# Who makes the low parts of the weights: GpSimd and VectorE together, or VectorE alone

## The edit

All low parts are made by VectorE. The semaphore of GpSimd's low parts goes away, and GpSimd keeps the rotary sums, the normalisations and the sums with the mask.

```diff
-def gpsimd_splits(c):
-    expert = c - INDEX["gu", 0]
-    return c > LEAD and (c % 3 == 1 if expert < 0 else c % 2 == 1 or expert in (2, 3, 4))
...
-DVE_LOW = [sum(1 if gpsimd_splits(i) else 2 for i in range(c + 1)) for c in range(NCHUNK)]
-POOL_LOW = [sum(gpsimd_splits(i) for i in range(c + 1)) for c in range(NCHUNK)]
+LOW_DONE = [HALVES * (c + 1) for c in range(NCHUNK)]
...
             if c >= RAW:
-                sp.wait_ge(dve_low, DVE_LOW[c - RAW])
-                if POOL_LOW[c - RAW]:
-                    sp.wait_ge(pool_low, POOL_LOW[c - RAW])
+                sp.wait_ge(dve_low, LOW_DONE[c - RAW])
...
         def low(c, which=None):
             for h in range(HALVES) if which is None else (which,):
-                if h == 1 and gpsimd_splits(c):
-                    continue
                 dve.wait_ge(act_high, HALVES * c + h + 1)
                 dve.tensor_tensor(w_low[:, c % SPLIT, half(h), :], raw[:, c % RAW, half(h), :],
                                   w_high[:, c % SPLIT, half(h), :].bitcast(F32), ALU.subtract).then_inc(dve_low, 1)
...
     def _(pool):
-        def low(c):
-            if gpsimd_splits(c):
-                pool.wait_ge(act_high, HALVES * c + HALVES)
-                pool.tensor_tensor(w_low[:, c % SPLIT, half(1), :], raw[:, c % RAW, half(1), :],
-                                   w_high[:, c % SPLIT, half(1), :].bitcast(F32), ALU.subtract).then_inc(pool_low, 1)
...
         def wait_parts(c, h):
-            if h == 1 and gpsimd_splits(c):
-                pe.wait_ge(pool_low, POOL_LOW[c])
-            else:
-                pe.wait_ge(dve_low, DVE_LOW[c] - (h == 0 and not gpsimd_splits(c)))
+            pe.wait_ge(dve_low, LOW_DONE[c] - (h == 0))
```

More of the change, by code:

```diff
@@ L204, in build @@
     stored = sem("stored")
-    act_high, dve_low, pool_low, pe_chunk, pe_half = (
-        sem(s) for s in ("act_high", "dve_low", "pool_low", "pe_chunk", "pe_half"))
+    act_high, dve_low, pe_chunk, pe_half = (sem(s) for s in ("act_high", "dve_low", "pe_chunk", "pe_half"))
     xn_ready, pe_turn_x, act_xt, dve_xt = sem("xn_ready"), sem("pe_turn_x"), sem("act_xt"), sem("dve_xt")
@@ L1005, in _ @@
     def _(pool):
-        def low(c):
-            if gpsimd_splits(c):
-                pool.wait_ge(act_high, HALVES * c + HALVES)
-                pool.tensor_tensor(w_low[:, c % SPLIT, half(1), :], raw[:, c % RAW, half(1), :],
-                                   w_high[:, c % SPLIT, half(1), :].bitcast(F32), ALU.subtract).then_inc(pool_low, 1)
-        def low_due(slot):
-            for c in LOW_DUE[slot]:
-                low(c)
         def add_rope(kind, g):
@@ L1060, in _ @@
         pool.tensor_copy(pick[:, :], col("pick", 3 * NH)).then_inc(pool_const, 1)
-        position = 0
-        low_due(position)
         add_rope("k", 0)
-        low_due(position + 1)
-        position += 2
         for g in range(NG):
[L1067 to L1071, removed]
+            add_rope("q", g)
             if g == 1:
                 add_rope("k", 1)
-            low_due(position + 1)
             if g >= 1:
                 normalise_z(g - 1)
-            low_due(position + 2)
-            position += 3
-        low_due(position)
         normalise_z(NG - 1)
-        for slot in range(position + 1, position + 7):
-            low_due(slot)
-        position += 7
         pool.wait_ge(bar_ready, 1)
         add_bar(0)
[L1086 to L1094, removed]
+        for g in range(1, NG):
+            add_bar(g)
+            normalise_prob(g - 1)
     @block.tensor
```

## The computation

```python
q = hidden_states @ Wq.T   # and k, v, gate: 4096, 1024, 1024, 4096 rows of 512
y = y / rms * gnorm_w * (gate * sigmoid(gate))
x = x + y @ Wo.T
...
h_q, h_k, h_v = x @ w_q.T, kv @ w_k.T, kv @ w_v.T
score = softmax(h_q @ h_k + position_bias, masked)
x = x + (score @ h_v) @ w_out.T
...
gu = einsum('th,eih->eti', x2, w_gate_up)      # 16 experts, top 2, and a shared one
out_e = einsum('eti,ehi->eth', silu(g) * u, w_down)
```

## Baseline

| | before |
|---|---|
| time, median of 2 runs | 339.19 us (338.87 to 339.52) |
| the profiled execution: time, span of its slowest core | 338.46 us, 336.7 us |
| TensorE matmul busy | 305.8 us (91%) |
| VectorE busy | 286.1 us (85%) |
| ScalarE busy | 238.8 us (71%) |
| GpSimd busy | 168.2 us (50%) |
| granted TensorE clock, core by core | 0.871 to 0.979 |
| chain of waits: TensorE, VectorE, GpSimd | 51%, 26%, 11% |

### Its profile

How to read it: one execution, slowest core, us unless ns; L and a number is a source line. 1 busy time by engine, 2 the same in 40 slices (tenths; PEclk the granted TensorE clock), 3 DMA queues, 4 the chain that set the end, 5 groups by cost and what they waited for, 6 DMA issues and landing times.

```text
span 336.7 us, 4429 instructions; the slowest of 8 cores (328.1 to 336.7 us)
## 1 busy us (share of the span) xinstructions
PE 305.8 (91%) x1419; PEld 248.6 (74%) x1419; DVE 286.1 (85%) x387; ACT 238.8 (71%) x440; POOL 168.2 (50%) x155
## 2 busy tenths in 40 slices
PE   5776998899999999999999999999989979597996
PEld 1564777687788788888788888888777758475785
DVE  2599798978878869687979999989999987969694
ACT  4489495865868669786899688688776867555650
POOL 1214099878887996734225624526536054533230
PEclk9698799988888888888888888889999998789899
DMA  6999987677478676599699997978977867478700
GB/s 156 308 345 361 311 265 249 225 214 293 159 238 261 231 257 219 188 340 310 190 308 317 268 331 238 295 248 249 275 267 213 271 223 206 167 252 251 247 1 31
DMA packets 13414, 82.31 MB, mean 244 GB/s; under 512 B 1744, under 2 KB 2256, under 8 KB 3920
## 3 DMA queue, kind: packets, MB, share of 16 engines
q1 hardware_dynamic: 13392, 82.04, 75.8%
HBM read 81.77 MB, written 0.26 MB: 244 GB/s over the span
## 4 chain that ended last, share of the span: by engine, by line
PE 51%; DVE 26%; POOL 11%; issue 6%; DMA 3%; ACT 2%; SPq 1%; DVEq 0%; POOLq 0%
DVE w_low L608 13%; PE ps_proj L127 10%; PE ps_proj L128 9%; PE ps_proj L129 9%; PE ps_turn L1188 4%; PE ps_out L127 3%; DMA raw<-in_v 3%; PE ps_out L128 3%; PE ps_out L129 3%; POOL w_low L1010 2%; POOL tok_q L1020 2%; POOL ssq L1036 2%; POOL ssq L1034 2%; PE ps_score L1289 2%; POOL ssq L1030 1%
## 5 line engine op out<-in xcount | busy, mean ns | idle before, releaser
L608 DVE TENSOR_TENSOR w_low<-raw,w_high 128x1024 fp32r<-128x1024 f32 x122 | 180.9, 1508 | 5.9 <-ACT w_high L325 5.8
L325 ACT ACTIVATE w_high<-raw 128x1024 fp32r<-128x1024 f32 x150 | 149.8, 1064 | 11.9 <-PE ps_out L129 5.0
L1010 POOL TENSOR_TENSOR w_low<-raw,w_high 128x1024 fp32r<-128x1024 f32 x28 | 73.9, 2644 | 73.5 <-ACT w_high L325 73.5
L127 PE MATMUL ps_proj<-w_high,xt_high 128*128 128x512 f32 x152 | 68.7, 452 | 6.8 <-DVE w_low L608 4.5
L129 PE MATMUL ps_proj<-w_high,xt_low 128*128 128x512 f32 x152 | 65.6, 432 | 0.0
L128 PE MATMUL ps_proj<-w_low,xt_high 128*128 128x512 f32 x152 | 65.6, 431 | 0.0
L127 PEld LDWEIGHTS ps_proj<-w_high,xt_high 128*128 128x128 f32 x152 | 32.7, 215 | 15.7 <-DVE w_low L608 7.9
L129 PEld LDWEIGHTS ps_proj<-w_high,xt_low 128*128 128x128 f32 x152 | 32.6, 214 | 7.4
L128 PEld LDWEIGHTS ps_proj<-w_low,xt_high 128*128 128x128 f32 x152 | 32.8, 216 | 5.9
L127 PE MATMUL ps_out<-w_high,left_high 128*128 128x512 f32 x76 | 33.3, 438 | 2.2 <-DVE left_low L802 2.2
L129 PE MATMUL ps_out<-w_high,left_low 128*128 128x512 f32 x76 | 31.6, 416 | 0.0
(11 more groups left out here) (222 smaller groups left out, 514.7 us busy)
## 6 DMA issues: line engine op xcount, KB each, us to landing
raw<-in_gu SPq DMA_DIRECT2D x10, 1024.0 KB, 6.7
raw<-in_q SPq DMA_DIRECT2D x8, 1024.0 KB, 7.4
raw<-in_gate SPq DMA_DIRECT2D x8, 1024.0 KB, 6.5
raw<-in_o SPq DMA_DIRECT2D x8, 1024.0 KB, 6.2
raw<-in_xk SPq DMA_DIRECT2D x8, 1024.0 KB, 7.8
raw<-in_xv SPq DMA_DIRECT2D x8, 1024.0 KB, 6.8
raw<-in_xq SPq DMA_DIRECT2D x8, 1024.0 KB, 8.4
raw<-in_xo SPq DMA_DIRECT2D x8, 1024.0 KB, 6.7
```

What stands on the lines that cost most here:

```text
L127: pe.matmul(out, lh, rh, start=first, stop=False)
L325: act.activation(w_high[:, c % SPLIT, half(h), :], raw[:, c % RAW, half(h), :], ACT.Copy).then_inc(act_high, 1)
L608: dve.tensor_tensor(w_low[:, c % SPLIT, half(h), :], raw[:, c % RAW, half(h), :], w_high[:, c % SPLIT, half(h), :].bitcast(F32), ALU.subtr ...
L1010: pool.tensor_tensor(w_low[:, c % SPLIT, half(1), :], raw[:, c % RAW, half(1), :], w_high[:, c % SPLIT, half(1), :].bitcast(F32), ALU.subt ...
```

## Expected

No single engine was taken as the bound: TensorE and VectorE nearly full in projections, waits through VectorE's low parts in cross-attention and experts. Stage terms, summed as -4 to 0 us, gave 337.5 us, range 332 to 345.

## On the chip

Faster: a run takes 4.5% less time than it did.

The kernel after takes 321.40 us (median of 11 runs, 320.43 to 321.82), against 338.58 us before (10 runs, 334.01 to 340.04) beside it: a ratio of 0.955, 95% interval 0.951 to 0.959. The profiled execution took 320.88 us, and its cores span 315.4 to 318.6 us, where before they spanned 328.1 to 336.7 us. Medians here are of all executions, while ratios leave out those in which the cores of one die ran over 1% longer than the other's at a lower clock.

A forecast was written before the change was run, and what follows sets the result against it.

The forecast's parts named there:

- turn-taking: VectorE's low parts: beside GpSimd's they are stretched, so all 150 at about 1.22 us take 183 us, against 180.9 now.
- its three terms: Stage sums: self-attention 0 to +3 us, cross-attention -3, routing -1; their sum was given as -4 to 0 us.
- Experts: Routing: two tiny VectorE operations give back 4.4 us, about three inserted low parts take 3.7, so -1 us.
- Cross-attention: Cross-attention: about 0.8 us given back in each of four VectorE-bound groups, so -3 us.
- Self-attention: Self-attention: about 1.2 us more per group, against 4.3 us of VectorE idle in 30 us; 0 to +3 us.
- The way to the other side: Self-attention groups and routing: inserted low parts delay short operations TensorE awaits by 1.22 us, about 350 us; slower chance 0.11.
- The rival that dense work of TensorE does it: Follow-up forecast without the 28 halves: denser TensorE work lowers the clock to 0.81 on some cores; no chance given.

## Review

### Why the prediction was wrong

**The cause, which the prediction had.** It said that GpSimd and VectorE take turns rather than work in parallel, so that 28 low parts more leave VectorE's load the same (183 us on low parts against 180.9). 185.2 us were measured. This turn-taking is the main cause of the outcome, and it was shown three ways. With the 28 halves made by nobody the kernel took 302.5 us, so GpSimd's making them cost 35 us and VectorE's 19. With 28 idle subtractions of GpSimd added to the kernel after, VectorE's mean low part rose from 1271 to 1447 ns and the time to 349.1 us. With idle memsets (fills with zero) of about the same length in their place the mean was 1296 ns, and the executions with the clock intact took 330.5 to 330.9 us: the same places, but GpSimd only wrote. Of the 28 us that the idle subtractions cost, some 8 us are thus not turn-taking: self-attention lengthened by as much with the memsets. So a subtraction of VectorE with both inputs in SBUF and a GpSimd operation that reads SBUF wait for each other. The Trainium skill has this rule in "SBUF — State Buffer", section "Who interferes with whom": a VectorE instruction with two SBUF inputs contends with a GpSimd one that reads SBUF, and not with one that only writes; these traces agree, 1447 against 1296 ns. That TensorE had merely waited for GpSimd's later halves is ruled out as the main cause: the trace of before shows one such wait, 2.6 us, and nobody waited for the idle subtractions.

**The size of the gain: the step that failed.** The forecast was 337.5 us, from a sum that it gave as -4 to 0 us (its three terms, 0 to +3, -3 and -1, add up to -4 to -1); the measured change was -17.2 us. VectorE's load was taken as one figure for the whole kernel, which hardly changes, and the gain was then priced in the few rows that had been read. By stage the load does change, and falls where VectorE sets the pace. From a core of before to one of after, both near full clock, VectorE's busy time rose by 4.8 us in self-attention and fell by 8.7 us in cross-attention and by 3.6 us in the experts. With GpSimd's 20 low parts behind self-attention left as they were, and only the other 8 moved to VectorE, the kernel took 337.0 us, as before within the noise (ratio 0.997), and VectorE was busy for 291.4 us instead of the 280.4 of after.

- Experts: forecast -1 us, measured about -8 us (59.5 to 51.6 us, on cores near full clock in the mean). The forecast priced two short routing operations and set three inserted low parts against them. It left out two more that were stretched (a normalisation, 1.89 us instead of 0.74, and a subtraction of 128x16 elements, 1.66 instead of 0.23): routing, from the residual sum to the finished weights of the experts, went from 20.0 to 16.4 us. And it left out the loop over the pairs of experts, where before three VectorE parts took 5.71 us and two 4.55 us beside one of GpSimd, and after four take 4.63 us; that gave the other 4 us or so. Part of both goes with TensorE's clock: following waits of 4.16 and 2.16 us for the stretched work it was at the lower level (0.50, 1.2 GHz) in two stretches, where some 14 products started 0.43 us apart instead of 0.23, an estimate of 3 us; on the core of after it stayed at 1.00.
- Cross-attention: forecast -3, measured -6.5 us (116.2 to 109.7). The saving of 0.8 us in a group came out near (the period went from 12.33 to 11.7 us), but partly by luck. By the forecast's own figures three parts go from 6.53 to 3.7 us and one of 1.22 us is added, which gives 1.6 us; in fact three still take 4.31 us beside GpSimd's normalisation, and VectorE then waits 0.33 us for ScalarE. The group was counted four times, because the slowest core was read, on which TensorE at a clock of 0.81 hid VectorE until 225 us. On the cores near full clock VectorE set the pace from about 175 us on, and the first low parts of the stage were stretched too (two in 4.54 us).
- Self-attention: forecast 0 to +3, measured +2.8 us from one core to the other and about 2 us in the mean over the cores near full clock. That no time is given back there was right: with the split kept in self-attention alone, cores whose clock held took 315.0 and 317.0 us, as in after.
- The clock: not in the sum at all. The trace of before had it at 0.81 in the stretch of self-attention that was read, and it was taken as given. Before, one to four pairs of cores ran at 0.83 to 0.90 in 19 of 20 executions on two chips, and the slowest core sets the time. After, no core fell below 0.952 in twelve executions. What this is worth is seen within one kernel on one chip: before took 334.7 us in the one execution of 13 in which no pair fell, and 337.6 us in the median; the kernel with idle memsets took 330.5 to 330.9 us without a fall and 335.4 to 335.9 us with one. That is 3 to 5 us of the 17. On another chip no pair fell at all, and before took 332.9 us there, 11.5 us more than after in the other runs; the three stages on cores near full clock give 11.6 us.

**The way to the other side.** A low part inserted in front of a short operation was feared to cost 1.22 us each time, 350 us in all. Self-attention may show a trace of it, the 2 to 3 us above, which are hardly more than cores differ. Behind it the opposite happened: after holds four parts between two short operations in 4.63 us, less than the three parts (5.71 us) that stood there before.

**What lowers the clock to 0.81 is open in part.** The rival that dense work of TensorE does it fell: without the 28 halves TensorE is busiest (92%) and its clock stayed at 0.977 or more, on the same chip on which it fell with GpSimd's subtractions. With eight of GpSimd's low parts in self-attention alone it fell in every execution, and the time was some 5 us above the 321 us of after; with the other 20 alone it fell in eight of ten. Idle memsets were enough too, in three of five executions. So extra work on GpSimd goes with the fall, but in which of its operations or coincidences the cause lies was not found, and it differs by chip: with 20 pairs of memsets behind self-attention nothing fell, but on that chip nothing fell in before either. The Trainium skill, "TensorE: Matmul & The Clock Gate", Part 1, tells of a limit of 13/16 of the clock for a whole die once a third core runs dense products. The level agrees (0.81), the reach doesn't: here cores fell in pairs (4 and 5 of one execution at 0.988 and 0.978, 6 and 7 of the same die at 0.89), and all eight cores of after ran dense products without it.

### What to carry to other kernels

Before work is given to GpSimd, compare the mean of the VectorE operations that run beside it with that of undisturbed ones: if the difference times their number is as large as the work moved, nothing was taken off VectorE, and if both read SBUF expect that. Add this up stage by stage, not over the kernel, and on a core whose clock is intact, as a slower TensorE hides the loss on the others. And look at the granted clock of all cores: here it fell where GpSimd had more to do.

### What was not expected of the hardware

- VectorE waited for nearly a whole GpSimd instruction, however short its own: in before a comparison of 128x16 elements took 2.47 us instead of 0.23, and a low part of VectorE up to 3.44 us instead of 1.22, that is, nearly one GpSimd part of 2.35 us more.
- A low part (two inputs in SBUF) isn't held up by a memset of GpSimd, three in 4.31 us with and without it, but the comparison of 128x16 is: 1.02 us instead of 0.23, to the end of a memset of 0.95 us.
- Stretched work on VectorE can cost TensorE more than the wait: in before, following a wait of 4.16 us, TensorE ran from 285.4 to 288.3 us at the lower level of its clock (0.50) while busy throughout, with products 0.43 us apart instead of 0.23.
- Granted clocks fall by pairs of cores (0 and 1, 2 and 3, 4 and 5, 6 and 7), each pair at its own time: in before cores 2 and 3 from about 66 us, cores 6 and 7 only after 180 us.
- How much of this a chip does differs from chip to chip: the kernel before took 339.0, 337.6 and 332.9 us (medians) on three of them.
